# Summing the first block's expert results on PE in front of attention, with GpSimd's next sums behind the norm

## The diff under test

For block 0, PE sums each tile as products with the identity into a PSUM bank of its own (`first_sum`): all four rows for even tiles, two for odd tiles, whose rows DVE adds in pairs first (`pair_sum`). DVE adds each tile's bank to `xt` and takes its statistics at once (`tile_sum`); `ln_moments` is the rest of the old `ln_stats`. GpSimd no longer sums tiles of block 0, and starts on block 1 only when the norm of block 0 is done. The loads of tiles 4 and 5 wait for PE's sums of tiles 0 and 1; the loads behind them wait for GpSimd's sums as before, with counts that leave block 0 out.

```diff
 def results(layer, b):                                   # SP
-        if layer == 0 and t >= TT:
-            sp.wait_ge(cb_dn[t % 2], t // 2)
+        if layer == 0 and TT <= t < TT + 2:
+            sp.wait_ge(f_mm, t - TT + 1)
+        if layer == 0 and t >= TT + 2:
+            sp.wait_ge(cb_dn[t % 2], (t - TT) // 2)
...
 # GpSimd
-combine(0, 1)
-combine(0, 3)
 ln_pow(("e", 0))
+pool.wait_ge(ln_x, n_rank["e", 0] + 1)
 for b in range(N_BLK):
...
         for t in range((b + 1) * TT, (b + 2) * TT):
-            combine(0, t)
+            combine(t)
...
 # DVE
+def pair_sum(t):
+    at, loads = result(0, t)
+    dve.wait_ge(pl_in[at], 16 * loads)
+    nc.vector.tensor_tensor(res[at][:, 0:2], res[at][:, 0:2], res[at][:, 2:4], ALU.add).then_inc(c_pair, 1)
+
+def tile_sum(t):
+    dve.wait_ge(f_mm, t + 1)
+    link(nc.vector.tensor_tensor(xt[:, t, 0:D], xt[:, t, 0:D], ps[:, 2 + t, 0:D], ALU.add))
+    linked()
+    nc.vector.bn_stats(bst[:, t], xt[:, t, 0:D]).then_inc(ln_st, 1)
...
-combine(0, 0)
-combine(0, 2)
-combined(dve, 0, 0)
-ln_stats(("e", 0))
+pair_sum(1)
+tile_sum(0)
+tile_sum(1)
+pair_sum(3)
+tile_sum(2)
+tile_sum(3)
+ln_moments(("e", 0))
 ln_norm(("e", 0))
...
 # PE
+def first_sum(t):
+    at, loads = result(0, t)
+    pe.wait_ge(pl_in[at], 16 * loads)
+    if t % 2:
+        pe.wait_ge(c_pair, t // 2 + 1)
+    n = 2 if t % 2 else TOP_K
+    for k in range(n):
+        mm = nc.tensor.matmul(ps[:, 2 + t, 0:D], ident[:], res[at][:, k], start=k == 0,
+                              stop=k == n - 1, skip_group_check=True)
+    mm.then_inc(f_mm, 1)
+
+for t in range(TT):
+    first_sum(t)
 for c in range(DC):
     t_att(0, c, c)
```

More of the change, by code:

```diff
@@ L325, in build_program @@
         f_mm = sem("f_mm")
+        c_pair = sem("c_pair")
         tx_mm = sem("tx_mm")
@@ L391, in result, with combined @@
             return i, t // N_RES + 1 + (NT // 2 - 1 if i < 2 else 1 if i < TT else 0)
-        def combined(eng, layer, b):
+        def combined(eng, b):
             for i in range(2):
-                eng.wait_ge(cb_dn[i], TT // 2 * (N_BLK * layer + b + 1))
+                eng.wait_ge(cb_dn[i], TT // 2 * b)
         o_in, o_out, o_m1 = 0, DC * 2 * D_IN, DC * 2 * D_IN + CT * D
@@ L514, in results @@
                     i, _ = result(layer, t)
-                    if layer == 0 and t >= TT:
-                        sp.wait_ge(cb_dn[t % 2], t // 2)
+                    if layer == 0 and TT <= t < TT + 2:
+                        sp.wait_ge(f_mm, t - TT + 1)
+                    if layer == 0 and t >= TT + 2:
+                        sp.wait_ge(cb_dn[t % 2], (t - TT) // 2)
                     if layer == 1 and t >= N_RES:
-                        sp.wait_ge(f_mm, t - N_RES + 1)
+                        sp.wait_ge(f_mm, TT + t - N_RES + 1)
                     sp.dma_start(res[i].bitcast(U32), y_of[:, t]).then_inc(pl_in[i], 16)
@@ L605, in expert_rows, with combine @@
                     y_rows(j)
[L607 to L610, removed]
+            def combine(t):
+                at, loads = result(0, t)
+                i, y, n = t % 2, res[at], (t - TT) // 2 * 2
                 pool.wait_ge(pl_in[at], 16 * loads)
                 nc.gpsimd.tensor_tensor(y[:, 0:2], y[:, 0:2], y[:, 2:4], ALU.add).then_inc(cb_y[i], 1)
-                pool.wait_ge(cb_y[i], n // 2 * 2 + 1)
+                pool.wait_ge(cb_y[i], n + 1)
                 nc.gpsimd.tensor_tensor(y[:, 0], y[:, 0], y[:, 1], ALU.add).then_inc(cb_y[i], 1)
-                pool.wait_ge(cb_y[i], n // 2 * 2 + 2)
+                pool.wait_ge(cb_y[i], n + 2)
                 nc.gpsimd.tensor_tensor(xt[:, t, 0:D], xt[:, t, 0:D], y[:, 0], ALU.add).then_inc(cb_dn[i], 1)
@@ L994, in ln_stats, with ln_moments @@
             def ln_stats(n):
-                r = n_rank[n]
                 for t in range(TT):
                     nc.vector.bn_stats(bst[:, t], xt[:, n[1] * TT + t, 0:D]).then_inc(ln_st, 1)
+                ln_moments(n)
+            def ln_moments(n):
+                r = n_rank[n]
                 dve.wait_ge(ln_st, TT * (r + 1))
@@ L1311, in end @@
                     if b < LAST and h == 6:
-                        combined(dve, 0, b + 1)
+                        combined(dve, b + 1)
                         ln_stats(("e", b + 1))
@@ L1363, in _ @@
             for b in range(N_BLK):
-                dve.wait_ge(f_mm, TT * (b + 1))
+                dve.wait_ge(f_mm, TT * (b + 2))
                 link(nc.vector.tensor_tensor(xb(b), tok_sum(2 * b), xb(b), ALU.add))
@@ L1749, in result_sum @@
                 if t % 2:
-                    pe.wait_ge(cb_y[1], NT + t // 2 + 1)
+                    pe.wait_ge(cb_y[1], NT - TT + t // 2 + 1)
                 n = 2 if t % 2 else TOP_K
```

## What the kernel has to compute

```python
x = norm(x + mamba_and_mlp(x))       # mixing layer
x = norm(x + moe_32_experts(x))      # 4 experts of 32 for each token, weighted and summed
x = norm(x + attention(x))           # 16 heads of 128, 4 key/value heads
x = norm(x + moe_16_experts(x) + shared_expert(x))
```

```python
def _layernorm(x, eps=1e-05):
    m = jnp.mean(x, axis=-1, keepdims=True)
    v = jnp.var(x, axis=-1, keepdims=True)
    return (x - m) / jnp.sqrt(v + eps)
```

## Baseline

| | |
|---|---|
| time, median of 3 runs | 1514.06 us (1513.06 to 1515.87) |
| the profiled execution | 1514.95 us, span 1513.0 us |
| PE busy | 1295.0 us (86%) |
| DVE busy | 905.7 us (60%) |
| ACT busy | 633.3 us (42%) |
| POOL busy | 611.5 us (40%) |
| chain that ended last | PE 66%, DVE 14%, ACT 6%, DMA 5%, issue 5%, POOL 4% |

### One profiled run, no edit

The page is one execution under the profiler, slowest core; times in us unless marked ns, Lnnn a source line. Parts: engine busy times, 40 slices in busy tenths (PEclk is TensorE's granted clock), DMA queues, the critical chain, the costliest instruction groups (busy, mean ns, idle before and its releaser), DMA issues.

```text
span 1513.0 us, 22959 instructions
## 1 busy us (share of the span) xinstructions
PE 1295.0 (86%) x7292; PEld 1038.8 (69%) x7292; DVE 905.7 (60%) x2570; ACT 633.3 (42%) x1609; POOL 611.5 (40%) x586
## 2 busy tenths in 40 slices
PE   4697887259999899389999899999997799999976
PEld 3586786136556556288999899888896576666655
DVE  3556755525445455478788888788786544444436
ACT  5434421024434334165656565555564233333320
POOL 0322425657666666500011103422314415777743
PEclk9798988579999999599999999999999899999998
DMA  3100001379989998400000100100001137999967
GB/s 109 60 1 1 30 30 59 108 274 355 369 314 353 329 340 296 148 1 1 1 15 15 39 1 29 59 12 26 34 11 50 67 121 248 330 334 329 324 223 236
DMA packets 75238, 215.08 MB, mean 142 GB/s; under 512 B 13936, under 2 KB 35056, under 8 KB 75120
## 3 DMA queue, kind: packets, MB, share of 16 engines
q1 hardware_dynamic: 50160, 147.25, 27.4%
q0 software_dynamic: 22848, 64.28, 12.7%
q10 hardware_dynamic: 2112, 2.10, 0.4%
HBM read 170.97 MB, written 42.60 MB: 141 GB/s over the span
## 4 chain that ended last, share of the span: by engine, by line
PE 66%; DVE 14%; ACT 6%; DMA 5%; issue 5%; POOL 4%; SPq 0%; POOLq 0%; DVEq 0%; ACTq 0%
PE ps L444 33%; PE ps L1519 13%; PE ps L1542 9%; DMA xg<-xs,xix 3%; PE ps L1605 3%; PE ps L1508 2%; PE ps L1531 2%; POOL xs L574 2%; DVE xt L1008 1%; DVE cacc L966 1%; ACT pr L840 1%; DVE smx L1256 1%; PE ps L1462 1%; DVE bst L997 1%; DVE pr L1264 1%
## 5 line engine op out<-in xcount | busy, mean ns | idle before, releaser
L1519 PE MATMUL ps<-wg,xts 128*128 128x448 f32 (+1 forms) x696 | 297.0, 509 | 0.3 <-issue 0.3
L586 POOL DMA_INDIRECT xg<-xs,xix x174 | 168.0, 966 | 62.9 <-issue 51.6
L1542 PE MATMUL ps<-wg,ats 112*128 112x256 f32 (+1 forms) x696 | 191.2, 397 | 2.0 <-DVE ats L1196 1.0
L1542 PEld LDWEIGHTS ps<-wg,ats 112*128 112x128 f32 (+1 forms) x696 | 118.8, 190 | 97.5 <-DVE ats L1196 87.6
L574 POOL DMA_INDIRECT xs<-xt,slots x128 | 130.7, 1021 | 95.3 <-DVE slots L1093 58.0
L549 POOL TENSOR_TENSOR rstd<-vin,half_c 128x4 f32<-128x4 f32 x16 | 17.4, 1090 | 372.7 <-DVE vin L1002 372.7
L1196 DVE COPY ats<-ps 112x256 f32<-112x256 f32 (+1 forms) x174 | 73.5, 422 | 140.8 <-PE ps L1531 140.8
L592 POOL DMA_INDIRECT ys<-pl,yix x116 | 117.7, 1015 | 74.2 <-ACT pl L801 36.7
L786 ACT ACTIVATE sg<-ps 128x224 f32<-128x224 f32 (+1 forms) x174 | 59.1, 339 | 184.6 <-PE ps L1519 184.6
L840 ACT ACTIVATE pr<-ps,smx 128x256 f32<-128x256 f32 x256 | 117.6, 478 | 1.9 <-DVE smx L1258 1.7
L1519 PEld LDWEIGHTS ps<-wg,xts 128*128 128x128 f32 x696 | 106.1, 192 | 1.6 <-issue 1.3
(11 more groups left out here) (250 smaller groups left out, 3621.9 us busy)
## 6 DMA issues: line engine op xcount, KB each, us to landing
wg<-in_moe SPq DMA_DIRECT2D x95, 704.0 KB, 6.2
wg<-in_moe SPq DMA_DIRECT2D x79, 608.0 KB, 5.5
pl<-ys SPq DMA_DIRECT2D x18, 512.0 KB, 4.0
wg<-ys SPq DMA_DIRECT2D x14, 512.0 KB, 7.9
pl<-in_w_att SPq DMA_DIRECT2D x10, 512.0 KB, 7.7
mraw<-in_w_mix SPq DMA_DIRECT2D x7, 512.0 KB, 4.9
xg<-xs,xix POOLq DMA_INDIRECT x174, 5.1
xt<-in_x SPq DMA_DIRECT2D x4, 512.0 KB, 6.3
```

The costliest lines, as they stand in the source:

```text
L586: pool.indirect_dma_start(xg[g % NX][:].bitcast(U32), None, xs, bass.IndirectOffsetOnAxis(ap=xix[:, j:j + 1], axis=0)).then_inc(xg_in[g % ...
L1519: mm = nc.tensor.matmul(ps[:, 2 + g % 2, 0:n], xts[g % 2][:, c], wg[g % NW][:, c * n:(c + 1) * n], start=c == 0, stop=c == DC - 1, skip_gr ...
L1542: mm = nc.tensor.matmul(ps[:, 6 + g % 2, 0:D], ats[g % 2][0:n, k], wg[g % NW][0:n, o + k * D:o + (k + 1) * D], start=k == 0, stop=k == 1, ...
```

## On the chip

The kernel needs nearly the same time, 0.32% less.

| | kernel before | changed kernel | ratio, 95% interval |
|---|---|---|---|
| first comparison, medians of 20 and 20 runs | 1513.62 us | 1508.68 us | 0.9968 (0.9955 to 0.9982) |
| second comparison, medians of 23 and 12 runs | 1512.05 us | 1511.13 us | 0.9991 (0.9975 to 1.0007) |
| span of the profiled execution | 1513.0 us | 1507.3 us | |

The first comparison says 2.7 to 6.8 us faster (1513.62 us times the distances from 1), the second, taken later, between 3.8 us faster and 1.1 us slower. (A ratio is not the quotient of the two medians beside it.) Single runs of one kernel spread over 6 to 15 us in this study, and the medians of the kernel before alone lie between 1511.45 and 1513.62 us, so the trace, in which one stretch can be compared between kernels, is the finer instrument here.

What follows compares the result with a forecast made beforehand. A serial chain of four loads, sums and norm before PE's transposes was taken as the bound; the norm, ending at 625.1 instead of 630.10, saves 5.0 us, the clock 0.3, giving 1508.8 us, range 1506.2 to 1511.2.

Steps and rivals of the forecast that it cites:

- PE's sums let the norm start sooner: Block 0, sums on PE replacing chained DVE and GpSimd sums: norm starts near 623.7, 2.2 of the 5.0 us.
- the norm itself gets shorter: Block 0's norm on DVE: with GpSimd waiting it takes 1.4 us instead of 4.23, a gain of 2.8 us.
- the TensorE clock: Attention's start on PE: earlier sums might raise the granted clock of 0.52; 0.3 us counted.
- PE's sums at 0.46 us a matmul: PE's sums of block 0: priced from the last stage, 5.46 / 12 = 0.46 us a matmul.
- What the prediction summed behind that point: After tile 3's load: pair sum 0.69, two matmuls 0.9, add 0.4, statistics 0.37, handoffs 0.3 us.
- The strongest way to the other side: Block 0: tiles 4 and 5 load ahead of tile 3 (3.0 us), norm keeps 4.23 (2.8 us); 1514.9 us.

## Afterwards

### Why the prediction was right, and which step of it failed

The prediction named 1508.8 us, 5.3 under the 1514.06 of before: 2.2 because PE's sums let the norm start sooner, 2.8 because the norm itself gets shorter, 0.3 for the TensorE clock. The first comparison measured 1508.68, 4.8 us faster by its ratio. But the traces bear out only about half of that sum: the norm.

**Main cause.** What the change gains is the norm. Its four `tensor_scalar` operations on DVE took 4.23 us while GpSimd added block 1, and 1.38 us with GpSimd waiting. The prediction put this at 2.8 us, and it was 2.85. With the wait added alone to the old kernel the norm takes 1.38 us and PE's transposes for attention start 18.99 us after GpSimd's last scatter of expert results, against 21.90 before and 18.83 with the whole change; with the sums on PE but without the wait the norm takes 4.24 us and the transposes start at 21.76. The view of that line in the kernel before, in this stretch, and in the changed kernel, with shortest, median and longest duration in ns and the first and last start in us; then GpSimd's additions of block 1 in the kernel before, with start and duration in us:

```profile
L1008 DVE TENSOR_SCALAR xt<-xt,mv,rstd x4: 873/1116/1358, 625.9 to 628.8; 128x256 f32<-128x256 f32 x4
```

```profile
L1012 DVE TENSOR_SCALAR xt<-xt,mv,rstd x4: 406/407/411, 621.8 to 622.7; 128x256 f32<-128x256 f32 x4
```

```profile
625.83 1.25 POOL L612 TENSOR_TENSOR pl<-pl 128x512 f32<-128x512 f32 x1
627.15 0.72 POOL L614 TENSOR_TENSOR pl<-pl 128x256 f32<-128x256 f32 x1
627.96 0.72 POOL L616 TENSOR_TENSOR xt<-xt,pl 128x256 f32<-128x256 f32 x1
628.63 1.31 POOL L612 TENSOR_TENSOR pl<-pl 128x512 f32<-128x512 f32 x1
```

One operation takes 407 ns alone. Beside GpSimd the four take 1358, 873, 883 and 1348 ns, in this order (1116 is only the middle between the two short and the two long ones): they start nearly in step with GpSimd's additions of 1.25, 0.72, 0.72 and 1.31 us, and each lasts 0.04 to 0.16 us longer than the addition beside it. The additions are hardly longer for it (1.27, 0.73, 0.72 and 1.27 us in the changed kernel, with the norm out of the way). The Trainium skill says in "SBUF — State Buffer", section "Who interferes with whom", that DVE and GpSimd share a pair of ports, that `tensor_scalar` can use both pairs in one of its modes, and that whoever issues first then has the shared pair for the whole instruction while the other fully blocks. The traces agree: GpSimd's addition started 0.04 us before the norm, and DVE got through one operation for each addition. That the ports are the reason is what the page says; the runs show the delay and who bears it.

**The step that failed: PE's sums at 0.46 us a matmul.** The prediction took the price from the last stage, where PE sums in the same way: 5.46 us for 12 records of the profile, as if each record were one `matmul` call. With it, it had the norm start 2.2 us sooner. Each of these float32 calls leaves two records: 12 calls added 24 to PE's count (7,292 to 7,316). So a call costs 0.91 us at the lower level of the clock, 1.2 GHz or 0.50 in the clock column (5.42 us for 12 records, 0.45 each). PE had been idle for 7.31 us before the sums and began at that level, as it had in the last stage. Tile 0's four products ended about 3.8 us after its load (610.88 to 614.70) and not 1.8; DVE, which takes its work in order, waited 1.65 us for them and came to tile 3's pair at 617.13, while its load had landed by about 606.90 + 8.44 = 615.3 (with PE kept busy ahead of the sums, its pair began 8.44 us after the loads were issued). What the prediction summed behind that point was right, 2.66 us from tile 3's pair to the end of the statistics, against 619.97 - 617.13 = 2.84 measured; but it counted from the landing of the load, 1.8 us too soon. In the end the norm began 0.23 us sooner than with the chained sums in one profile of the changed kernel and 0.25 later in the other (17.39 and 17.87 us after the last scatter, 17.62 before). With 56 transposes added to keep PE busy ahead of the sums, tile 0's products took 1.99 us and the norm started 13.09 us after the loads were issued, 1.76 sooner than without them and close to the 12.9 of the prediction (623.7 for the start of the norm, less 610.79 for the loads of the kernel before). So a call cost twice what the prediction took, because it took records for calls. At the lower level of the clock that held up the norm; at the higher one, where four calls take 1.99 us, it did not; and DVE's order of the tiles is where the delay was passed on.

**The clock.** The prediction counted 0.3 us for the clock rising earlier at attention's start because of PE's sums. It did rise sooner, 6.2 us after the first transpose (623.19 to about 629.4) against 9.2 in the kernel before (630.15 to about 639.4); but with the wait alone, without PE's sums, it rose after 7.0 and 8.3 us in two profiles, and with the whole change, profiled again, after 6.8, so the sums are not shown to be the reason. And it fell once more at the second head of attention. The 2 us stretches of the changed kernel show it in the clock column (busy us, clock, DMA share, GB/s):

```profile
627.00:629.00 2.00, 2.00 (x6) 0.50 0.70 202
629.00:631.00 2.00, 2.00 (x9) 0.82 0.50 127
637.00:639.00 2.00, 0.17 (x2) 1.00 0.71 214
639.00:641.00 2.00, 1.14 (x6) 0.74 0.14 48
641.00:643.00 2.00, 2.00 (x11) 0.50 0.00 0
643.00:645.00 2.00, 2.00 (x18) 0.90 0.00 0
```

PE waits 2.69 us for the first exponentials there, in the kernel before too, where the clock stayed at 1.00. Of the 3.07 us gained at the first transpose 2.6 were left at the first head's output (47.37 against 44.78), and 2.0 in the second profile of the changed kernel.

**Why the total came out right: in good part by luck.** The trace gives 2.0 to 2.6 us and the first comparison 4.8, with 2.7 as its lower bound. That the changed kernel's median came within 0.2 us of the forecast, though the 2.2 us of PE's sums were missing, is luck. Of the 5.7 us between the spans of the two profiled executions 3.89 lie ahead of the last scatter, in work that the change doesn't touch: the first expert stage, with the same work in all, took from 288.1 to 293.8 us in seven profiles of the kernels of this study. A second comparison, 12 runs of the changed kernel and 23 of the one before, gave a ratio of 0.9991 (0.9975 to 1.0007). The wait alone, timed beside the kernel before twice, gave 0.9994 (0.9973 to 1.0015) and 0.9996 (0.9978 to 1.0014). A gain of 2 to 3 us, or 0.13 to 0.2%, agrees with the trace and touches both of the changed kernel's intervals; that the change gains more, as the first comparison taken alone says, was not shown, and whether its sums add a few tenths up to the first head (2.0 and 2.6 us sooner with the whole change, 1.2 and 2.1 with the wait alone) is open.

**The strongest way to the other side**, as the prediction saw it, was that the early loads of tiles 4 and 5 get ahead of tile 3's (3.0 us) and that the norm keeps its 4.23 us (2.8 us); its 1514.9 us is the forecast with both added and the 0.3 us for the clock left out. Neither came about. Tile 0's rows were free for tile 4's load only when PE had summed them (614.69), and tile 3's load had then nearly landed. The norm took 1.38 us.

### What to carry to other kernels

Look at what the other engines do during the last operations of a serial chain: here four normalisations were three times as long because GpSimd began in the same moment the next block's work, which it finishes at 636.2 us even when it waits and which nobody reads before 697.6, and one wait was worth more than moving twelve sums to PE. Before costing an engine by the records of a profile, count the records against the calls in the source, and price short PE work that follows an idle time at the lower level of the clock. Where single runs spread over more than the gain, compare stretches of the trace, counted from an event ahead of the change, and don't take a matching total for a confirmed sum.

### What the runs showed of the hardware that was not expected

Work added on PE ahead of the sums carried the clock over one idle time and not over the next: after 2.19 us without work tile 0's sums ran at the higher level (1.99 us for eight records), after 4.14 us without work the transposes ran at 0.50, though the 20 us before had 0.98. In six of the seven profiles the clock also fell a second time near the second head of attention, for some 3 us, where PE waits for the first exponentials (2.69 us in the changed kernel and in the kernel before); only the kernel before was spared in its one profile, so how often that happens was not measured.
